# Sign weights of the second layer taken during the gates, with its tiles spread evenly and the norm's steps reordered

### What is the reference?

```
xg    = gelu(x)                                   # x: (8, 2048, 1024), one sequence per core
for d in (fwd, bwd):                              # a gated linear recurrence in each direction
    xb     = xg @ Wx + bx
    gate_x = sigmoid(xb @ Wgx + bgx)
    gate_a = sigmoid(xb @ Wga + bga)
    a      = gate_a * sigmoid(a_logit)
    h      = linear_scan(a, sqrt(1 - a*a) * (gate_x * xb), reverse = d is bwd)
    out_d  = h @ Wo + bo
u  = (out_fwd + out_bwd) / 2 + x
x1 = layernorm(x + (gelu(u) @ ld_W + ld_b + x))   # eps 1e-5
w  = (ffn_weights >= 0) * 2 - 1                   # signs, +1 or -1
y  = clip((x1 @ w.T) * scale + bias, -100, 100)
out = layernorm(x1 + y)
```

### What was edited?

The signs of Wffn are taken in the gates, a half slab of 512 columns in each unit, from a new buffer; they are kept where the gates' fourth buffer was, and the square goes into the buffer of the sigmoid instead. Wffn and the ld bias are loaded by SyncE ahead of and during the gates. The x blocks 2 and 3 get buffers of their own. The two rows (scale and bias of the sign layer) are loaded by SyncE and first used behind L3. The order of W, L and F is the same in each group, with 12 F tiles ahead of L15 where there were 10, and four behind it where there were six. Products by 2 with the ld bias (`residual`) of L4 to L15 are done in the W units. In the last F tiles the step `nmean2`, which waits for ScalarE, comes last and not first. Not shown: each norm has one small VectorE step less, since the square's scale of 1/32 stands in for the product by 1/1024.

```diff
-PLAN += [("W", 1, o) for o in range(5)]
-PLAN += [("F", 0), ("W", 1, 5), ("F", 1), ("W", 1, 6), ("F", 2), ("W", 1, 7), ("F", 3)]
-PLAN += [("L", t) for t in range(4, 8)]
-for g in range(4):
-    PLAN += [("W", 2, 2 * g), ("W", 2, 2 * g + 1), ("F", 4 + g)]
-PLAN += [("L", t) for t in range(8, 12)]
-PLAN += [("W", 3, 0), ("W", 3, 1), ("W", 3, 2), ("F", 8), ("W", 3, 3), ("W", 3, 4), ("W", 3, 5), ("F", 9),
-         ("W", 3, 6), ("W", 3, 7)]
-PLAN += [("L", t) for t in range(12, 16)]
-LAST = list(range(10, 16))
+for q in range(1, 4):
+    for g in range(4):
+        PLAN += [("W", q, 2 * g), ("W", q, 2 * g + 1), ("F", 4 * q - 4 + g)]
+    PLAN += [("L", 4 * q + t) for t in range(4)]
+LAST = list(range(12, 16))
...
-FIN = {t: t - 4 for t in range(4, 14)}
+FIN = {t: t - 4 for t in range(4, 16)}
...
+    wt_sb = nc.alloc_sbuf_tensor("wt_sb", [128, 512], F32)
...
-    tb_ap = [f32v(A4, 24576, 2048), f32v(A5, 24576, 2048)]
-    wt_ap = [f32v(SL, 0, 1024), f32v(SL, 4096, 1024)]
-    wld, wsg = A3.ap()[:, 0:8192], A3.ap()[:, 8192:16384]
+    wld = A3.ap()[:, 0:8192]
+    def wsg(k):
+        return (A4 if k < 4 else A5).ap()[:, 12288 + (k % 4) * 1024: 12288 + (k % 4 + 1) * 1024]
     def xf(i):
-        return f32v(A4, (i % 2) * 4096, 1024)
+        return f32v(SL, (i % 2) * 4096, 1024) if i in (2, 3) else f32v(A4, (i % 2) * 4096, 1024)
...
     def load_xf(e, i):
-        if i >= 2:
-            e.wait_ge(s_u, 2 * i - 2)
+        if i in (2, 3):
+            e.wait_ge(s_gx, 16)
+            e.wait_ge(s_ga, 16)
+        if i >= 4:
+            e.wait_ge(s_u, 2 * i - 6 if i < 6 else 2 * i - 2)
...
(SyncE, behind the loads of x)
+        e.dma_start(ldb_sb[:], row(0)).then_inc(d_rows[0], 16)
+        for n in range(16):
+            if n > 0:
+                e.wait_ge(s_sgn, n)
+            e.dma_start(wt_sb[:], w_hbm["Wffn"].ap()[:, n * 512:(n + 1) * 512]).then_inc(d_wt, 16)
         e.wait_ge(s_scan, 15)
-        load_xf(e, 0)
-        load_xf(e, 1)
-        e.dma_start(ldb_sb[:], row(0)).then_inc(d_rows[0], 16)
-        load_xr(e, 0)
-        load_xr(e, 1)
-        load_xf(e, 2)
-        load_xf(e, 3)
-        load_xr(e, 2)
-        load_xr(e, 3)
+        for i in range(4):
+            load_xf(e, i)
+        for t in range(4):
+            load_xr(e, t)
         load_xf(e, 4)
         load_xf(e, 5)
+        e.wait_ge(s_gxx, 16)
+        e.dma_start(fsc_row, row(1)).then_inc(d_rows[1], 16)
+        e.dma_start(fbi_row, row(2)).then_inc(d_rows[2], 16)
...
(GpSimd, behind the loads of Wld)
-        for k in range(2):
-            e.dma_start(wt_ap[k], slab("Wffn", k)).then_inc(d_wt[k], 16)
-        e.wait_ge(s_scan, 16)
-        e.dma_start(fsc_row, row(1)).then_inc(d_rows[1], 16)
-        e.dma_start(fbi_row, row(2)).then_inc(d_rows[2], 16)
-        for k in range(2, CH):
-            e.wait_ge(s_sgn, k - 1)
-            e.dma_start(wt_ap[k % 2], slab("Wffn", k)).then_inc(d_wt[k % 2], 16)
...
(ScalarE, gates; VectorE multiplies by ga_ap in the place of tb_ap)
-            e.activation(tb_ap[p], ab_ap[p], AF.Square).then_inc(s_asq, 1)
+            e.activation(ga_ap[p], ab_ap[p], AF.Square).then_inc(s_asq, 1)
...
(VectorE, gates, behind the product of gate_x and xb)
+            e.wait_ge(d_wt, 16 * (n + 1))
+            e.tensor_scalar(wsg(n // 2)[:, (n % 2) * 512:(n % 2 + 1) * 512], wt_sb[:], 0.0, 0.5,
+                            ALU.is_ge, ALU.subtract).then_inc(s_sgn, 1)
...
(VectorE, behind the gates)
+        def rows_ready():
+            e.wait_ge(d_rows[1], 16)
+            e.tensor_scalar_mul(fsc_row, fsc_row, 2.0).then_inc(s_rows, 1)
+            e.wait_ge(d_rows[2], 16)
+            e.tensor_scalar_add(fbi_row, fbi_row, 100.0).then_inc(s_rows, 1)
+            e.wait_ge(s_rows, 2)
...
         residual(0)
-        e.wait_ge(d_rows[1], 16)
-        e.tensor_scalar_mul(fsc_row, fsc_row, 2.0).then_inc(s_rows, 1)
-        e.wait_ge(d_rows[2], 16)
-        e.tensor_scalar_add(fbi_row, fbi_row, 100.0).then_inc(s_rows, 1)
-        e.wait_ge(s_rows, 2)
...
(W units)
-                if q == 1 and o < 4:
-                    sign(2 + o)
-                if q == 1 and o == 4:
-                    sign(6)
-                    sign(7)
-                if o == 1:
-                    residual(4 * q)
+                if o % 2 == 1:
+                    residual(4 * q + o // 2)
...
(L tiles)
-                if t % 4 < 3:
+                if t < 3:
                     residual(t + 1)
                 var1(t)
-                if t == 2 or t == 3:
-                    sign(t - 2)
...
+                if t == 3:
+                    rows_ready()
             else:
-                if t - 2 in LAST:
-                    nmean2(t - 2)
                 scaled(t)
                 if owed is not None:
                     res2(owed)
                 biased(t)
                 if t - 1 in LAST:
                     var2(t - 1)
+                if t - 2 in LAST:
+                    nmean2(t - 2)
                 owed = t
```

More of the change, by code:

```diff
@@ L123, in ff @@
             return f32v(A1, (t - 12) * 4096, 1024)
-        return f32v(SL, (t % 4) * 4096, 1024) if t % 4 < 2 else f32v(A4, 16384 + (t % 4) * 4096, 1024)
-    fsc_row, fbi_row = f32v(A5, 24576, 1024), f32v(A5, 28672, 1024)
+        return f32v(SL, (t % 4) * 4096, 1024) if t % 4 < 2 else f32v(A3, 8192 + (t % 4) * 4096, 1024)
+    fsc_row, fbi_row = f32v(A3, 24576, 1024), f32v(A3, 28672, 1024)
     def stat(norm, t, j):
@@ L149, in build_program @@
     d_wld = [sem(f"d_wld{i}") for i in range(8)]
-    d_wt = [sem(f"d_wt{i}") for i in range(2)]
-    d_xf = [sem(f"d_xf{i}") for i in range(2)]
+    d_wt = sem("d_wt")
+    d_xf = [sem(f"d_xf{i}") for i in range(4)]
     d_xr = [sem(f"d_xr{i}") for i in range(4)]
@@ L204, in load_xf @@
     def load_xf(e, i):
-        if i >= 2:
-            e.wait_ge(s_u, 2 * i - 2)
-        e.dma_start(xf(i), x_hbm.ap()[:, i * 1024:(i + 1) * 1024]).then_inc(d_xf[i % 2], 16)
+        if i in (2, 3):
[3 more added lines that the diff above has]
+            e.wait_ge(s_u, 2 * i - 6 if i < 6 else 2 * i - 2)
+        e.dma_start(xf(i), x_hbm.ap()[:, i * 1024:(i + 1) * 1024]).then_inc(d_xf[i if i < 4 else i % 2], 16)
     def load_xr(e, t):
@@ L293, in gpsimd_program @@
         for i in range(4):
-            e.wait_ge(d_out[i], 48 if i < 2 else 32)
+            e.wait_ge(d_out[i], 48)
     def tensor_program(e):
@@ L418, in tensor_program @@
                 e.wait_ge(d_x1t[t % 4], 16 * (q + 1))
+                if t == 0:
+                    e.wait_ge(s_sgn, 16)
                 for k in range(CH):
-                    if t == 0:
-                        e.wait_ge(s_sgn, k + 1)
-                    mm = tile_matmuls(it, x1t(q)[:, k, c:c + 128], rowslab(wsg, k), k)
+                    mm = tile_matmuls(it, x1t(q)[:, k, c:c + 128], wsg(k), k)
                 mm.then_inc(s_ff, 1)
@@ L453, in scalar_program @@
             e.wait_ge(s_a, n + 1)
-            e.activation(tb_ap[p], ab_ap[p], AF.Square).then_inc(s_asq, 1)
+            e.activation(ga_ap[p], ab_ap[p], AF.Square).then_inc(s_asq, 1)
             e.wait_ge(s_asq, n + 1)
-            e.activation(tb_ap[p], tb_ap[p], AF.Sqrt, bias=1.0, scale=-1.0).then_inc(s_t, 1)
+            e.activation(ga_ap[p], ga_ap[p], AF.Sqrt, bias=1.0, scale=-1.0).then_inc(s_t, 1)
         def gelu_u(q, o):
@@ L472, in square1 @@
                 e.wait_ge(s_wo, 32)
-            e.activation(x1(t), xr(t), AF.Square, accum_out=stat(0, t, 1)).then_inc(s_sq1, 1)
+            e.activation(x1(t), xr(t), AF.Square, scale=1.0 / 32, accum_out=stat(0, t, 1)).then_inc(s_sq1, 1)
         def rstd1(t):
             e.wait_ge(s_var1, t + 1)
-            e.activation(stat(0, t, 4), stat(0, t, 3), AF.Ln, bias=eps_ap).then_inc(s_ln1, 1)
+            e.activation(stat(0, t, 4), stat(0, t, 3), AF.Ln, bias=eps_ap, scale=-1.0).then_inc(s_ln1, 1)
             e.wait_ge(s_ln1, t + 1)
@@ L487, in square2 @@
             e.wait_ge(s_r2, t + 1)
-            e.activation(x1(t), ff(t), AF.Square, bias=dvec_sb[:, 41:42], accum_out=stat(1, t, 1)).then_inc(s_sq2, 1)
+            e.activation(x1(t), ff(t), AF.Square, bias=dvec_sb[:, 41:42], scale=1.0 / 32,
+                         accum_out=stat(1, t, 1)).then_inc(s_sq2, 1)
         def rstd2(t):
             e.wait_ge(s_var2, t + 1)
-            e.activation(stat(1, t, 4), stat(1, t, 3), AF.Ln, bias=eps_ap).then_inc(s_ln2, 1)
+            e.activation(stat(1, t, 4), stat(1, t, 3), AF.Ln, bias=eps_ap, scale=-1.0).then_inc(s_ln2, 1)
             e.wait_ge(s_ln2, t + 1)
@@ L533, in vector_program @@
         e.memset(eps_ap, EPS).then_inc(s_const, 1)
-        e.memset(dvec_sb[:, 41:42], -100.0).then_inc(s_const, 1)
+        e.memset(dvec_sb[:, 41:42], -100.0 / 32).then_inc(s_const, 1)
         e.memset(dvec_sb[:, 42:43], 0.0).then_inc(s_const, 1)
@@ L563, in vector_program @@
                          ).then_inc(s_gxx, 1)
+            e.wait_ge(d_wt, 16 * (n + 1))
```

(25 more changed lines are left out.)

### What does the profiler show before the change?

The page is one execution under the profiler, slowest core; times in us unless marked ns, Lnnn a source line. Parts: engine busy times, 40 slices in busy tenths (PEclk is TensorE's granted clock), DMA queues, the critical chain, the costliest instruction groups (busy, mean ns, idle before and its releaser), DMA issues.

```text
span 623.7 us, 7236 instructions; the slowest of 8 cores (612.7 to 623.7 us)
## 1 busy us (share of the span) xinstructions
PE 566.2 (91%) x2560; PEld 251.8 (40%) x2560; DVE 358.1 (57%) x415; ACT 302.5 (48%) x317; POOL 49.2 (8%) x96
## 2 busy tenths in 40 slices
PE   2999999999999999999999998495999999999940
PEld 0334444444444444444444443141444444444410
DVE  0154444413777776777777662554578547646773
ACT  2153000016677777776767731231348445635556
POOL 2004000001111111111110030011001000100000
PEclk9999999999999999999999998698899999999985
DMA  8899800003334433433340299297117812930513
GB/s 166 150 298 162 137 0 1 1 9 60 51 50 61 76 51 51 64 55 50 52 68 17 45 223 283 103 215 244 35 34 154 252 40 59 281 95 17 118 69 135
DMA packets 38387, 62.90 MB, mean 101 GB/s; under 512 B 19408, under 2 KB 19408, under 8 KB 38352
## 3 DMA queue, kind: packets, MB, share of 16 engines
q0 software_dynamic: 13248, 29.37, 25.2%
q1 hardware_dynamic: 24960, 33.04, 20.2%
q10 hardware_dynamic: 144, 0.04, 0.0%
HBM read 68.72 MB, written 8.39 MB: 124 GB/s over the span
## 4 chain that ended last, share of the span: by engine, by line
PE 76%; DMA 13%; DVE 4%; issue 3%; ACT 2%; POOL 1%; DVEq 0%; SPq 0%; ACTq 0%; POOLq 0%
PE ps L357 35%; PE ps L390 15%; PE ps L342 9%; PE ps L299 6%; PE ps L399 6%; PE ps L401 5%; DMA A<-rows 5%; DMA SL<-Wffn 4%; DMA A<-Wxf 3%; DMA A<-x 1%; DVE A L622 1%; DVE A L627 1%; DVE A L572 1%; POOL A L262 0%; DVE A L585 0%
## 5 line engine op out<-in xcount | busy, mean ns | idle before, releaser
L357 PE MATMUL ps<-A,SL 128*128 128x512 bf16 x1024 | 221.2, 379 | 0.0
L357 PEld LDWEIGHTS ps<-A,SL 128*128 128x128 bf16 x1024 | 100.2, 98 | 120.8
L390 PE MATMUL ps<-A 128*128 128x512 bf16 x512 | 118.6, 390 | 21.7 <-DVE A L595 7.8
L550 DVE TENSOR_SCALAR A<-ps,vecs_sb 128x512 bf16<-128x512 f32 x64 | 47.1, 750 | 78.5 <-PE ps L299 47.3
L390 PEld LDWEIGHTS ps<-A 128*128 128x128 bf16 x512 | 50.3, 100 | 87.7 <-issue 32.0
L299 PE MATMUL ps<-A 128*128 128x512 bf16 x256 | 60.8, 400 | 14.4 <-DMA A<-Wxf 13.0
L448 ACT ACTIVATE A<-ps,vecs_sb 128x2048 f32<-128x2048 f32 x16 | 31.5, 1969 | 84.6 <-PE ps L357 84.4
L566 DVE TENSOR_TENSOR A<-A 128x2048 f32<-128x2048 f32 x16 | 36.7, 2292 | 51.3 <-ACT A L456 51.3
L342 PE MATMUL ps<-A 128*128 128x512 bf16 x256 | 55.4, 379 | 0.0
L399 PE MATMUL ps<-A,WO 128*128 128x512 bf16 x192 | 47.1, 390 | 0.0
L451 ACT ACTIVATE A<-ps,vecs_sb 128x2048 f32<-128x2048 f32 x16 | 31.5, 1969 | 32.0 <-PE ps L357 32.0
(11 more groups left out here) (78 smaller groups left out, 430.6 us busy)
## 6 DMA issues: line engine op xcount, KB each, us to landing
A<-x SPq DMA_DIRECT2D x31, 512.0 KB, 10.6
A<-xt SPq DMA_DIRECT2D x16, 512.0 KB, 7.6
SL<-Wffn POOLq DMA_DIRECT2D x8, 512.0 KB, 7.5
out<-SL POOLq DMA_DIRECT2D x6, 512.0 KB, 6.1
out<-A SPq DMA_DIRECT2D x6, 512.0 KB, 2.7
A<-Wxf POOLq DMA_DIRECT2D x8, 256.0 KB, 20.1
A<-Wxb POOLq DMA_DIRECT2D x8, 256.0 KB, 11.3
SL<-Wgxf POOLq DMA_DIRECT2D x8, 256.0 KB, 3.8
```

The lines of the kernel that those rows point to most:

```text
L357: mm = e.matmul(bank(4 * g + t), slab_ap[2 * g + n % 2][:, k * 128:(k + 1) * 128], xb.ap()[:, k * 2048 + t * 512: k * 2048 + (t + 1) * 512 ...
L390: mm = e.matmul(tile_pair(it)[:, h * 512:(h + 1) * 512], lhs, rhs[:, h * 512:(h + 1) * 512], start=k == 0, stop=k == CH - 1)
L550: e.tensor_scalar_add(xb.ap()[:, o * 2048 + q * 512: o * 2048 + (q + 1) * 512], bank(u % 8), vcol(bias, o)).then_inc(s_xb, 1)
```

### How long did it take before?

| | |
|---|---|
| time, median of 3 runs | 624.47 us (623.82 to 652.27) |
| profiled execution, its time and its span | 625.38 us, 623.7 us |
| TensorE busy | 566.2 us (91%), 2560 matmuls |
| VectorE, ScalarE busy | 358.1 us (57%), 302.5 us (48%) |
| chain that ended last, transfers of `rows` and `Wffn` | 5% and 4% of the span |
| TensorE clock granted, 385 to 400 us / 445 to 595 us | 0.73 / 1.00 of full speed |
| VectorE, F tile: scale, bias, clip with residual | 1.22 us each (128 x 1024) |
| VectorE, L tile: sum with residual / product by 2 and ld bias | 1.22 us each |

### What was expected?

The prediction took TensorE to bound the kernel up to the end of the gates, with losses in the middle and tail behind. Its sum was 624.5 - 25 (middle) + 2 (late slabs) - 11 (tail) = 590 us, range 584 to 602.

### What happened to the run time?

New time over old: 0.9655, so faster.

| | before | after |
|---|---|---|
| time, median | 624.15 us | 602.65 us (601.43 to 603.46, 4 runs) |
| ratio of the times | | 0.9655, 95% interval 0.9633 to 0.9678 |
| profiled execution: time, span | 625.38, 623.7 us | 601.43, 599.9 us (core 4) |
| end of the first W units to start of L4 | 80.3 us | 66.2 us |
| end of L15 to end of the last apply | 43.1 us | 28.2 us |

The kernel became faster, by 21.5 us where 34 were forecast, and 602.65 lies just above the range of 584 to 602. Medians count every run; one of the four runs before, one with the signs put back behind the gates and one with the norm's wait put first again were in a slower state of the chip, and without them these medians are 623.84, 612.21 and 604.03 us.

What follows compares the result with a forecast made beforehand.

Steps and rivals of the forecast that it cites:

- The gates would not notice the signs: Gates: one half-slab sign per unit fits in VectorE time that waits for ScalarE anyway, so nothing was expected from this stage.
- The way to the other side: Gates bound by Wffn's single buffer, loads 1 us late in 16 units, and L0 20 us late: 626 us; slower had 0.01.
- The middle would give 25 us less 2 for late slabs: First output units' end to L4: all three waits should go, saving 25 us of 80.3, with 2 us left for late slabs.
- The allowance for late slabs: Middle: 2 us added back to the sum for late Wld or xr slabs.
- x slabs that crowd Wld: Part of the 626 us case: x slabs crowd Wld so that L0 starts 20 us late.
- The tail would give 11 us: End of L15 to last apply: 43.1 us becomes about 25, and two F tiles (6.9 us) move ahead, saving 11 us.
- 4.3 had been estimated: Tail: VectorE's pitch per F tile, 5.90 us before, estimated at 4.3 us for its three operations and small ones.
- The first scale was set 3.5 us behind the end of L15: Tail: 3.5 us counted for the first product, as the first term of the about 25 us.
- the last tile's chain: Tail: the closing term of the about 25 us, set at some 9 us.
- The three pitches: Tail: with four tiles left, three pitches of some 4.3 us each, a term of the about 25 us.
- The sum: Whole kernel: 624.5 - 25 + 2 - 11 = 590 us, from the middle's saving, the late slabs and the tail's saving.

### Why the direction was right and the size was not

**The main cause.** Two stretches count: the middle, from the end of the first W units to the start of L4, and the tail, from the end of L15 to the last apply. The change gained 21.5 us (624.15 to 602.65) because it took the signs of Wffn and their loads out of the middle (with them put back alone the kernel took 612.33 us, 9.7 more), and because in the last tiles it moved VectorE's wait for the norm's scale behind VectorE's own work (with six last tiles the kernel took 601.88 us, and with the wait put first again as well 608.04, 6.2 more). It did not gain the 34 us that were forecast because the weights Wld, which the next matmuls need, landed late beside SyncE's loads of x, residuals and rows; with 3.5 MB of these loads held back until Wld had landed, the kernel took 591.36 us, 11.3 less.

**The gates would not notice the signs: right.** They took 221.0 us before and after, and TensorE has no idle time in them in either profile. The half-slab sign takes 0.42 us in a stretch where VectorE still waits 2.85 us for ScalarE. The way to the other side, a Wffn load that lands late, did not come: the median load lands in 2.7 us, and no sign waits for one.

**The middle would give 25 us less 2 for late slabs: the step that failed.** The waits for the signs (7.3 us) and behind the load of the rows (7.8 us) did go. The allowance for late slabs was mis-sized: late slabs cost 11.1 us (7.5 us of waits and 3.6 us of matmuls at a lower clock behind them) and not 2, so the middle went from 80.3 us to 66.2 and gave 14.1 us. The prediction named this risk itself, x slabs that crowd Wld, but priced it at 2 us in the sum.

The kernel before held the warning: from 353 us on its DMA engines were busy without a break, its last Wld slab landed up to 24.5 us after it was asked for, by 385.9 us, while L0 began only at 382.2 and L2 was held by the rows until 398.9; the profiled core shows no wait for Wld, and of the other seven two do, of 0.6 and 0.8 us. The change asks for two x blocks and two residual blocks (2 MB) at 353 to 356 us and not from 370 on, while the ld bias (0.5 MB) leaves that stretch; the last slab then took 5 us longer to land (29.6 and not 24.5), and L0 begins earlier, so that the slabs bind. That these 2 MB alone made the 5 us was not tried, and they are not the whole: asked for at 359.6 us, the last slab would even with 24.5 us have landed at 384.1, where L0 at full clock needs it at about 380.9 (377.92 and 14 of its 16 matmuls), an estimated 3 us late.

One wait gave its place to the next: L0 to L3 took 28.2 us (379.8 to 408.1) before and 24.9 after, with VectorE's wait for the rows in the first and Wld in the second. So 10.7 of the 14.1 us that the middle gained came in the W and F units behind L3, 52.1 to 41.4 us, where the signs had been. Putting the signs back accounts for 9.6 of the 14.1; the other 4.5 are left, by difference, to the rows and the x loads, which were not tried alone.

The Trainium skill, "DMA: Bandwidth & Descriptors", section "Issuing engines are not separate DMA queues", says that transfers started by ScalarE, SyncE or GpSimd run on the same 16 DMA engines and interleave. The traces agree: Wld goes out from GpSimd and the x and residual loads from SyncE, and the slabs landed in at most 29.6 us with all twelve of SyncE's loads beside them and in at most 17.0 us with seven of these held back.

**The clock.** TensorE's granted clock was 1.00 of 2.4 GHz from 365 to 380 us, 0.66 on average from 380 to 395, the 15 us in which it waited for Wld, and 1.00 again from 395 to 410. That mix of its two levels, 2.4 and 1.2 GHz, goes with the 3.6 us by which 7.5 us of waits became 11.1. With the loads held back there was no wait, the clock was 1.00 over the same 15 us, and the four tiles took 13.8 us.

**The tail would give 11 us: right in the mechanism, 3 us too much.** The pitch, the time from one tile's scale to the next, fell from 5.90 to 4.08 us (4.3 had been estimated). The tail went from 43.1 to 28.2 us, of which 6.9 are the two tiles moved ahead of L15, so it gave 8.0 us. It took 28.2 us and not 25 since two of its terms were mis-sized. The first scale was set 3.5 us behind the end of L15 (one product), and it came 6.5 us behind; the last tile's chain was set at 9 us, and from its scale to the last apply it took 10.9 (585.92 to 596.82). The three pitches gave 2.1 us of this back, 10.8 (575.14 to 585.92) where 12.9 had been counted.

The late start has a cause that the trace shows: VectorE, in order, must first finish the norm of L15, which waits for ScalarE, whose period over L12 to L15 was some 3.7 us for a tile (its squares of the last three tiles start at 564.56, 568.30 and 572.03), against TensorE's 3.45. The kernel before had the same lag, 5.3 us (577.6 to the first scale at 582.91), and it was not put into the sum. And the moved wait and the smaller number of last tiles, which were counted together, are not two gains: the moved wait alone is worth 6.3 us of tail with six last tiles, and then four tiles instead of six are worth nothing (601.88 us with six). The 1.7 us that remain of the 8.0 are left, by difference, to the rest of the change.

**The sum.** The middle missed by 9.0 us (66.2 against 57.2) and the tail by 3.2; 590 + 9.0 + 3.2 is 602.2, and 602.65 was measured. That it closes this well is in part luck: the terms come from one profile of each kernel, on different cores, and the 1.7 us by which the two differ ahead of the gates are in none of them.

### What carries over to other kernels?

When waits are taken out of a stretch, look in the trace before for what lands or ends just behind them: here the next binding thing was there already, hidden by a few us. Where the DMA engines are full, as here, loads asked for early on one queue can delay what the next matmuls need from another; hold back what is needed later until that load has landed (here one wait, 11.3 us). An engine's wait for a slower partner inside a loop of tiles can be paid once for each tile, so moving it behind the engine's own work paid the more the more tiles stood behind it (6.3 us of tail with six, 3.2 with four).

### What did the hardware show that was not expected?

The loads of two queues slowed one another more than was allowed for: SyncE's loads of x were issued from 351.7 us on and GpSimd's of Wld from 356.0, and holding back SyncE's later seven shortened Wld's longest landing from 29.6 to 17.0 us. In this stretch TensorE's waits cost about half their length again in slower matmuls (7.5 us became 11.1).
